# A two-half program ahead of the expert loop, with the query and key transposes as fp32r matmuls

**Profiler page.** One profiled execution on the slowest core, in us unless ns is written; L12 is line 12 of the kernel. 1 busy time (PEld: TensorE's weight loads), 2 busy tenths in 40 slices (PEclk: granted clock), 3 DMA queues, 4 the chain that ended last, 5 costly groups with the idle time before them and its releaser, 6 DMA issues.

```text
span 373.7 us, 5506 instructions
## 1 busy us (share of the span) xinstructions
PE 301.3 (81%) x1516; PEld 223.4 (60%) x1516; DVE 293.6 (79%) x737; ACT 204.3 (55%) x389; POOL 69.2 (19%) x67
## 2 busy tenths in 40 slices
PE   4879689997799981296999999999999997692036
PEld 4545455654699831153788888888888884430025
DVE  4859948666799688869699999989898985558991
ACT  3222467885283257562666676666666663349820
POOL 6000549100030003201023222223222240000100
PEclk9976559999565696569799999999999999888558
DMA  5700000002300003000499778677767700000001
GB/s 146 204 1 2 0 0 2 3 3 58 168 0 3 0 0 85 1 0 2 114 227 206 181 185 177 165 185 179 166 158 190 171 2 0 0 0 0 0 1 58
DMA packets 34083, 28.42 MB, mean 76 GB/s; under 512 B 20419, under 2 KB 29647, under 8 KB 33936
## 3 DMA queue, kind: packets, MB, share of 16 engines
q1 hardware_dynamic: 34064, 28.19, 31.5%
HBM read 27.39 MB, written 0.79 MB: 75 GB/s over the span
## 4 chain that ended last, share of the span: by engine, by line
PE 59%; DVE 32%; ACT 4%; issue 3%; DMA 1%; DVEq 0%; ACTq 0%
PE PS L695 34%; PE PS L536 3%; PE PS L489 3%; PE PS L508 2%; DVE pmax L1635 2%; PE PS L809 2%; PE PS L523 2%; PE PS L794 2%; PE PS L739 1%; DVE BIG L1481 1%; PE PS L468 1%; PE PS L586 1%; ACT pexp L896 1%; DMA xt<-in_x_dram 1%; DVE BIG L1295 1%
## 5 line engine op out<-in xcount | busy, mean ns | idle before, releaser
L695 PE MATMUL PS<-hTs,wsplit 128*128 128x512 f32 x384 | 99.1, 394 | 0.0
L695 PEld LDWEIGHTS PS<-hTs,wsplit 128*128 128x128 f32 x384 | 72.0, 188 | 18.2 <-issue 0.8
L973 ACT ACTIVATE SQ<-PS 128x512 f32<-128x512 f32 (+1 forms) x66 | 39.4, 597 | 36.6 <-PE PS L695 34.4
L695 PE MATMUL PS<-qkT,wsplit 128*128 128x512 f32 x192 | 55.4, 398 | 1.1 <-DVE qkT L1587 1.0
L417 POOL TENSOR_TENSOR wsplit<-BIG,wsplit 128x384 fp32r<-128x384 f32 x32 | 32.9, 1029 | 122.1 <-ACT wsplit L1003 116.0
L1505 DVE TENSOR_TENSOR PS<-SQ,PS 128x512 f32<-128x512 f32 x62 | 42.9, 693 | 7.5 <-PE PS L695 7.3
L980 ACT ACTIVATE qkT<-PS 128x512 fp32r<-128x512 f32 x62 | 37.1, 598 | 14.9 <-DVE PS L1593 14.6
L1587 DVE TENSOR_TENSOR qkT<-PS,qkT 128x512 fp32r<-128x512 f32 x62 | 42.6, 687 | 2.4 <-ACT qkT L980 0.7
L1593 DVE TENSOR_TENSOR PS<-PS,BIG 128x512 f32<-128x512 f32 x62 | 42.8, 690 | 0.0
L695 PEld LDWEIGHTS PS<-qkT,wsplit 128*128 128x128 f32 x192 | 35.9, 188 | 10.3 <-DVE qkT L1587 2.1
L896 ACT ACTIVATE pexp<-PS 128x1024 f32<-128x1024 f32 x32 | 31.0, 1021 | 12.4 <-PE PS L523 12.3
(11 more groups left out here) (332 smaller groups left out, 514.0 us busy)
## 6 DMA issues: line engine op xcount, KB each, us to landing
BIG<-cw_dram SPq DMA_DIRECT2D x60, 256.0 KB, 3.9
BIG<-in_L_cond_W_dram SPq DMA_DIRECT2D x1, 2048.0 KB, 8.6
BIG<-in_L_ffn_We_gate_dram SPq DMA_DIRECT2D x32, 64.0 KB, 3.3
BIG<-in_L_ffn_We_up_dram SPq DMA_DIRECT2D x32, 64.0 KB, 3.0
BIG<-in_L_ffn_We_down_dram SPq DMA_DIRECT2D x32, 64.0 KB, 2.8
xt<-in_x_dram SPq DMA_DIRECT2D x1, 512.0 KB, 4.0
w_f<-in_L_cond_w_f_dram SPq DMA_DIRECT2D x2, 256.0 KB, 4.2
out_dram<-pexp SPq DMA_DIRECT2D x2, 256.0 KB, 2.4
```

The costliest lines, as they stand in the source:

```text
L695: m = T.matmul(dst, w[:, cw_, 0:n], x[:, cx, :], start=(start and i == 0), stop=(stop and i == 2), skip_group_check=skip)
L973: A.activation(sil[0:m, par, :], PS[0:m, par, :], ACT.Silu).then_inc(sem("silu_done"), 1)
```

**Starting point.**

| | before |
|---|---|
| median of 3 runs | 374.27 us |
| profiled execution, its own time | 375.54 us |
| span of the profile | 373.7 us |
| TensorE matmul busy | 301.3 us, 81% |
| VectorE busy | 293.6 us, 79% |
| ScalarE busy | 204.3 us, 55% |
| GpSimd busy | 69.2 us, 19% |
| mean granted TensorE clock | 0.836 |

**Task.**

```python
def layer0_cond(x, t_emb, ...):                    # D 128, H 16, FF 512
    sh_msa, sc_msa, g_msa, sh_mlp, sc_mlp, g_mlp = split(t_emb @ w_ada + b_ada, 6)
    xm = expmap0(layer_norm(logmap0(x)) * (1 + sc_msa) + sh_msa)
    q, k, v = (_to_heads(plin(xm, w, b)) for w, b in qkv)   # plin: expmap0(logmap0(x) @ w + b)
    attn = softmax(einsum('bhqd,bhkd->bhqk', logmap0(q), logmap0(k)) / sqrt(HD))
    out_h = expmap0(einsum('bhqk,bhkd->bhqd', attn, logmap0(v)))
    attn_out = plin(_from_heads(out_h), w_o, b_o)
    x = mobius_add(x, expmap0(g_msa * logmap0(attn_out)))
    xm = expmap0(layer_norm(logmap0(x)) * (1 + sc_mlp) + sh_mlp)
    ff = plin(plin(xm, w_f1, b_f1), w_f2, b_f2)    # 128 -> 512 -> 128
    return mobius_add(x, expmap0(g_mlp * logmap0(ff)))

def layer0_ffn(x, ...):                            # E 64, F 64, top 8 of 4 groups of 8
    tidx, tw = _gate(x, gate_w, gate_bias)
    y = sum over e of w_dense[:, e] * ((silu(x @ We_gate[e]) * (x @ We_up[e])) @ We_down[e])
    return y + silu(x @ Ws_gate) * (x @ Ws_up) @ Ws_down

def layer1_cond(x, ada_emb, ...):                  # W2: 128 -> 4 * 128 * 8, rank 8
    w = gelu(layer_norm(ada_emb) @ W1 + bias1) @ W2 + bias2
    a1, b1, a2, b2 = split(w, 4)
    mid = gelu(x @ base_down + (x @ a2) @ b2.T)
    return x + mid @ base_up.T + (mid @ b1) @ a1.T
# then the quantised feed-forward (128 -> 384 -> 128)
```

**Modification.** It acts on everything ahead of the expert loop. The attention is fed batch by batch: four qkv tiles, the head factors of the first half (4 tiles) and the split of batch 0 come before it, the rest is woven into its first groups. Query and key parts are kept as fp32r and transposed by an ordinary matmul with an fp32r identity. What follows attention is written as a list of steps for one half of the tokens; two such lists run alternately on TensorE, VectorE and ScalarE, in an order given by a table, the first half beginning inside the attention. The feed-forward's middle rows are gone: their squared norms come from a 128 by 128 Gram matrix of w_f1, made ahead of attention. The gates of the modulation are made as one small row block, stored, and loaded broadcast. The low-rank weights are made by 8 matmuls over 4 x 128 columns, and 4 for the bias, in place of 64 of 4 columns. The gyro addition's sums, before shared by GpSimd, ScalarE and VectorE, are VectorE operations with a row sum, but for one on ScalarE. Routing and mixing rows are also done by halves. The loop's and the tail's arithmetic are as before.

```diff
+        ident_r = sb("ident_r", [P, P], F32R)
...
+        FW = BIG1[:, 1, 0:KF * (2 * D + 1)].rearrange("p (k n) -> p k n", k=KF)
...
+        qkh = R32[:, 0:4 * TOK].rearrange("p (r k t h c d) -> p r k t h c d", r=2, k=2, t=TB, h=NH, c=4)
...
+        gram, fold0, gvec = GF[:, 0:D], GF[:, D:2 * D], GF[:, 2 * D:2 * D + 1]
+        fold1, bsq = GF[:, 2 * D + 1:3 * D + 1], GF[:, 3 * D + 1:3 * D + 2]
...
+        def qk_parts(b, k):
+
+
+            v = qkv[:, k, batch(b), :].rearrange("p t (h d) -> p (t h) d", d=HD).unsqueeze(2)\
+                .to_broadcast([P, W2, 2, HD])
+            parts = qkh[:, b % 2, k].rearrange("p t h c d -> p (t h) c d")
             return (v, parts[:, :, 0:2, :], parts[:, :, 2:4, :]) if k == 0 else \
                 (v, parts[:, :, 0:4:2, :], parts[:, :, 1:4:2, :])
 
...
+        QKT = {1: (4,), 2: (5,), 3: (6, 7), 6: (8, 9), 7: (10, 11), 9: (12,), 10: (13,), 11: (14, 15)}
+        BANK_X, BANK_Y = (6, 1), (7, 3)
...
+        WITH_GROUP = {6: ((0, 0.05),), 7: ((0, 0.4),), 8: ((0, 0.9),), 10: ((0, 1.05),), 11: ((0, 1.4),),
+                      12: ((0, 1.9),), 13: ((0, 2.9),), 14: ((1, 0.05), (0, 3.0)), 15: ((1, 0.9), (0, 3.1))}
+        BEHIND = (("half", 1, 1.9), ("half", 0, 3.9), ("half", 1, 2.9), ("half", 0, 4.3), ("fill", "cond"),
+                  ("half", 1, 3.2), ("half", 0, 4.9), ("half", 1, 3.9), ("half", 0, 5.3), ("half", 1, 4.3),
+                  ("half", 0, 5.9), ("half", 1, 4.9), ("half", 0, 6.9), ("fill", "low"), ("half", 1, 5.3),
+                  ("half", 0, 7.9), ("half", 1, 5.9), ("half", 0, 8.9), ("half", 1, 6.9), ("half", 0, 9.3),
+                  ("fill", "wq"), ("half", 1, 7.9), ("half", 0, 9.9), ("half", 1, 8.9), ("half", 0, 10.3),
+                  ("half", 1, 9.3), ("half", 0, 10.9), ("half", 1, 9.9), ("half", 0, 11.9), ("fill", "eff"),
+                  ("half", 1, 10.3), ("half", 0, 12.3), ("half", 1, 10.9), ("half", 0, 12.9), ("half", 1, 11.9),
+                  ("half", 0, 13.9), ("half", 1, 12.3), ("half", 0, 14.9), ("half", 1, 12.9), ("half", 0, 15.9),
+                  ("half", 1, 13.9), ("half", 0, 16.3), ("half", 1, 14.9), ("half", 0, 16.6), ("half", 1, 15.9),
+                  ("half", 0, END), ("half", 1, END))
...
+            def to(self, label):
+                while self.at <= label:
+                    self.at = next(self.parts, END + 1)
...
+            load(gatef, cw_dram[0:1, :].to_broadcast([P, TOK]), "ld_gates")
...
+            for k in range(KF):
+                m = T.transpose(PS[:, 5, k * P:(k + 1) * P], w_f1[:, k * P:(k + 1) * P], ident[:, :])
+            m.then_inc(sem("foldT_mm"), 1)
+            pe.wait_ge(sem("foldT_ready"), 1)
+            pe.wait_ge(sem("ld_f2"), 32)
+            pe.wait_ge(sem("nu_read"), 2)
+            for k in range(KF):
+                T.matmul(PS[:, 1, 0:2 * D + 1], FW[:, k, 0:D], FW[:, k, :], start=(k == 0), stop=(k == KF - 1))
+            for k in range(KF):
+                m = T.matmul(PS[:, 1, 2 * D + 1:3 * D + 2], FW[:, k, 2 * D:2 * D + 1].to_broadcast([P, P]),
+                             FW[:, k, D:2 * D + 1], start=(k == 0), stop=(k == KF - 1))
+            m.then_inc(sem("fold_mm"), 1)
...
                 for g in range(4):
-                    m = T.transpose(PS[:, qkT_bank(n), g * P:(g + 1) * P],
-                                    src[:, t, 4 * g:4 * g + 4, :, :].rearrange("p h c d -> p (h c d)"), ident[:, :])
+                    m = T.matmul(PS[:, qkT_bank(p), g * P:(g + 1) * P],
+                                 qkh[:, b % 2, k, i, 4 * g:4 * g + 4, :, :].rearrange("p h c d -> p (h c d)"),
+                                 ident_r[:, :], start=True, stop=True)
...
+            def half_parts(n):
+
+
+                xb, yb = BANK_X[n], BANK_Y[n]
+                yield 2
+                if n == 0:
+                    pe.wait_ge(sem("qkv_raw"), NT)
+                else:
+                    pe.wait_ge(sem("exp_done"), 2 * NGRP)
+                transposed(u, "oh_ready", 2 * n + 2, n, yb, "ohT_mm")
+                yield 3.05
+                pe.wait_ge(sem("ohT_ready"), n + 1)
+                pe.wait_ge(sem("ld_late"), LATE)
+                for t in range(HT):
+                    m = T.matmul(PS[:, yb, t * P:(t + 1) * P], uT[:, (HT * n + t) * P:(HT * n + t + 1) * P], w_o[:, :],
+                                 start=True, stop=True)
+                m.then_inc(sem("wo_mm"), 1)
+                yield 8
+                if n == 0:
+                    pe.wait_ge(sem("o_copied"), NGRP)
+                transposed(u, "u_ready", NT + HT * (n + 1), n, xb, "u2T_mm")
+                yield 9
+                pe.wait_ge(sem("uT_ready"), 2 * n + 4)
+                for t in range(HT):
+                    T.matmul(PS[:, yb, 4 + t:5 + t], uT[:, (HT * n + t) * P:(HT * n + t + 1) * P], gvec,
+                             start=True, stop=True)
+                pe.wait_ge(sem("squ_ready"), n + 2)
+                row_norms(n, yb, 0, "nu_mm")
+                T.matmul(PS[:, xb, :], gram, uT[:, cols(n)], start=True, stop=True).then_inc(sem("y_mm"), 1)
+                yield 10
+                pe.wait_ge(sem("z_ready"), n + 1)
+                for t in range(HT):
+                    m = T.matmul(PS[:, yb, 8 + t:9 + t], SQ[:, TOK + (HT * n + t) * P:TOK + (HT * n + t + 1) * P],
+                                 ones[:, 0:1], start=True, stop=True)
+                m.then_inc(sem("sums_mm"), 1)
+                for t in range(HT):
+                    m = T.matmul(PS[:, xb, t * P:(t + 1) * P], uT[:, (HT * n + t) * P:(HT * n + t + 1) * P], fold0,
+                                 start=True, stop=True)
+                m.then_inc(sem("f2_mm"), 1)
...
+                elif name == "low":
+                    pe.wait_ge(sem("ss_ready"), 1)
+                    T.transpose(PS[:, 0, 0:P], base_up[:, :], ident[:, :])
+                    T.transpose(PS[:, 0, P:P + NE], gate_w[:, :], ident[0:NE, 0:NE]).then_inc(sem("bup_mm"), 1)
+                    pe.wait_ge(sem("ss_ready"), 1)
+                    pe.wait_ge(sem("bias2_ready"), 1)
+                    pe.wait_ge(sem("ld_w2"), 16)
+                    pe.wait_ge(sem("o_copied"), NGRP)
+                    w2v = w2.rearrange("p (k d r) -> p k d r", k=4, r=R)
+                    for r in range(R):
+                        T.matmul(PS[:, 5, :].rearrange("p (k d) -> p k d", k=4), SS[:, r * P:(r + 1) * P], w2v[:, :, :, r],
+                                 start=(r == 0), stop=False, skip_group_check=True)
+                    for k in range(4):
+                        m = T.matmul(PS[:, 5, k * P:(k + 1) * P], bias2S[:, k, :], ident[:, :],
+                                     start=False, stop=(k == 3), skip_group_check=True)
+                    m.then_inc(sem("low_mm"), 1)
...
+            pe.wait_ge(sem("gf_ready"), 1)
             for grp in range(NGRP):
                 scores(2 * grp)
                 scores(2 * grp + 1)
+                if grp == 1:
+                    for t in (6, 7):
+                        pe.wait_ge(sem("qkv_raw"), t - 1)
+                        qkv_tile(t)
+                for p in QKT.get(grp, ()):
+                    qk_transposes(p)
                 if grp >= 2:
                     o_transposes(grp - 2)
                 if grp >= 1:
                     values(grp - 1)
+                for n, label in WITH_GROUP.get(grp, ()):
+                    halves[n].to(label)
+            o_transposes(NGRP - 2)
             values(NGRP - 1)
             o_transposes(NGRP - 1)
+            for item in BEHIND:
+                if item[0] == "fill":
+                    fill(item[1])
+                else:
+                    halves[item[1]].to(item[2])
...
-                        pe.wait_ge(sem("cw_ready"), 1 + turn * (n + 1))
+                        pe.wait_ge(sem("cw_ready"), 2 * n + 1 + turn)
+                    else:
+                        pe.wait_ge(sem("rep_ready"), 1)
                     if turn > 0:
-                        pe.wait_ge(sem("cwT_ready"), 2 * turn + n)
+                        pe.wait_ge(sem("cwT_ready"), 2 * (turn - 1) + n + 1)
                     for t in range(HT):
                         m = T.transpose(PS[0:parts, 6 + n, t * P:(t + 1) * P], src[:, HT * n + t, :], ident[:, :])
                     m.then_inc(sem("cwT_mm"), 1)
...
+            def gated_rows(k, n):
+
+                if n == 0:
+                    dve.wait_ge(sem("ld_gates"), 16)
+                dve.wait_ge(sem("ar_ready"), NT * k + HT * (n + 1))
+                step(V.tensor_tensor(wvc[:, half(n), :].rearrange("p (b i) d -> p b i d", b=2),
+                                     arc[:, half(n), :].rearrange("p (b i) d -> p b i d", b=2),
+                                     gates[:, 2 * n:2 * n + 2, k, :].unsqueeze(2).to_broadcast([P, 2, TB, D]), ALU.mult))
+
+            def gyro_sums(k, n):
+
+                s, src = st, (xt, x1c)[k]
+                for t in range(HT * n, HT * n + HT):
```

(123 more changed lines are left out.)

1192 lines of the change are left out of this document (581 added, 611 removed).

**Effect.** The edit cost 5.5% of the run time.

The changed kernel takes 395.64 us (median of 4 runs, 393.09 to 401.14) against 374.46 us before. The ratio is 1.0548, with a 95% interval from 1.0457 to 1.0638: slower by 5.5%. Executions in which the granted TensorE clock was disturbed are left out of every ratio here, and the changed kernels have more of them and scatter more than the kernel before (373.23 to 375.04 us), so medians are quoted with their range.

The account below looks back on a forecast made before the run. Ahead of the expert loop the prediction took one in-order VectorE chain, with TensorE at its joints, as the bound. Its sum was 374.3 - 13 + 3 + 2 - 2 = 364 us, range 353 to 374.

Parts of the forecast that it names:

- the attention stretch: 47 to 92 us, bound by TensorE: some 8 us of second-half VectorE work nearly fits beside 28.34 us; 3 us longer allowed.
- the stretch behind it: 92 to 177.8 us, bound by VectorE: its work goes from 70.4 to 83 us, the stretch to near 88 us.
- The start of attention: Ahead of attention: starting with one batch brings the first query and key transposes to about 31 us, 13 us earlier.
- The small operations: Behind attention: if 4 elements take as long as 8 (170 ns), about 100 more operations add 17 us on VectorE.
- the credit against it: Behind attention: the other half fills most of VectorE's 15 us of idle time, so the stretch grows only about 2 us.
- The fp32r transposes: In attention: single-pass fp32r transposes give some TensorE time back, counted within the 3 us longer allowed there.
- The mixing: Mixing transposes at 177.81 us, taking 5.47 us, lose their first half: 2 us back.
- strongest counter-case: Alternating halves do not hide waits: some 12 us idle on 83 us behind attention, attention grows 6 us; 377 us.

**Why the prediction was wrong.**

The prediction had 364 us, from 353 to 374, and gave slower a chance of 13%; 395.64 us were measured. Two terms of its sum failed, both on the side of the cost: the attention stretch, taken as 3 us longer, and the stretch behind it, taken as 2 us longer. Its picture of what VectorE pays for a small operation was right.

**The main cause.** Ahead of the expert loop the kernel is mostly a serial VectorE program. The change gave it more to do and took none of its idle time away. Up to the mixing transposes, where both kernels have done the same work, VectorE was busy for 133.4 us and idle for 44.4 us before (177.8 us), and busy for 154.2 us and idle for 46.2 us after (200.4 us). The added 20.8 us are nearly the whole delay of 22.6 us at that point. Such a sum alone proves no cause, but one run tests it behind attention: with 42 operations of the second half on 4 or 8 elements a row left out, that stretch took 94.1 us, where the change and three more kernels that leave it alone need 99.6 to 101.1 us, and the kernel went from 395.64 to 389.3 us. For the VectorE time added inside attention no run removed work; that it counts in the same way is argued. Why the idle time stayed is the second part of the cause: the waits removed ahead of attention (12.9 to 8.6 us) and behind it (16.1 to 15.1 us) came back inside it. There VectorE's idle time rose from 15.5 of 40.5 us to 22.6 of 61.3 us, as TensorE and ScalarE, which run their lists in order, had to wait for VectorE's and GpSimd's chains for the second half, and TensorE's waits in turn cost it its clock. With TensorE kept busy in those waits by useless matmuls the kernel took 386.77 us, 8.9 us less; VectorE's busy time was the same, 154.0 us, and its idle time 39.5 us.

**The start of attention: mechanism right, size nearly so.** The prediction had 13 us earlier; it came 10.5 us earlier (first exponential at 38.3 against 48.8 us). But it isn't a pure gain, since the second half's share is put off and not saved: put back ahead of attention, it moves the first exponential to 49.9 us, 1.1 us later than before the change.

**The attention stretch, allowed 3 us longer, took 20.8 us longer. This is the step that failed most.** The prediction added busy times: 8 us of new VectorE work next to 28 us in a stretch of 45 us "nearly fit". VectorE's busy time there rose by 13.7 us (25.0 to 38.75 us), and that it would still have fitted by its sum did not help. The runs show why.
- Every group of heads needs VectorE twice between matmuls (a copy, and a norm or another copy). A chain of dependent operations put between these delays them, whatever idle time VectorE has elsewhere. With the second half's rows and factors moved ahead of attention, the stretch fell from 61.3 to 52.6 us; with the first half's steps moved behind it, to 57.5 us. Neither made the kernel faster (400.2 and 402.71 us): the work was paid for where it went.
- The second half's queries and keys pass VectorE, GpSimd (two scalings of 1.05 us), ScalarE and GpSimd again. In ScalarE's list the copy waits for GpSimd ahead of an exponential, so TensorE stood still for 3.72 us at 60 us.
- After such gaps the granted clock is 0.50: four transposes took 1.12 us instead of 0.66 us, 16 value matmuls 1.94 us instead of 1.07 us. The mean clock over attention was 0.90 before and 0.82 after. Filling the gaps brought it to 0.91 and the stretch to 56.9 us. The Trainium skill, "TensorE: Matmul & The Clock Gate", section "What's actually happening", says that "the default state is throttled, and activity releases the throttle"; this run agrees.
- The transposes of queries and keys come two sets to a group in one PSUM bank, where before they came one set to a group. TensorE waited 5.8 us in attention for VectorE to empty the bank, 0.5 us before. No run put the old order back, so what this costs beyond those waits is open.

What is left is not settled. With both halves' work moved out, attention still took 53.9 us, 13.4 us above the old 40.5, but at a mean clock of 0.74 there and in an execution of 411.95 us. Groups were 4.1 us apart at 0.50 and 2.4 us at full clock, as before the change. Two other executions of that kernel took 399.91 and 400.77 us, and no trace of them is kept, so how long its attention takes at a good clock is not known. No run had all woven work out and the clock held at once.

**The small operations: right, and not offset.** The prediction said that an operation on half the width costs the same, and it nearly does: 162 ns on 4 elements, 167 ns on 8. It expected VectorE's busy time behind attention at 83 us; up to the mixing transposes 85.7 us were measured. What failed is the credit against it: "The other half now fills most of the 15 us in which it stood idle". The idle time there went from 16.1 to 15.1 us only, so the stretch took 100.8 us, not 88, and 12.3 us longer than before instead of 2. Two halves taking turns in one in-order list fill a wait only where the table places the other half's work exactly there, and each half still waits for its own transposes, copies and matmuls.

**The fp32r transposes gave nothing.** The prediction counted some TensorE time back for them. Four take 0.63 to 0.67 us in either form, and with the fp32 transposes restored the changed kernel took 392.84 us (391.93 to 394.95), no slower.

**The mixing: a right size by luck.** The prediction had 2 us back, since half of the mixing transposes would be done earlier. None was: all 24 stand behind the first experts in TensorE's list and run from 200.44 us, as the second half's routing ends. From there to the loop's last activation 3.6 us did come back, for other reasons: the transposes took 4.1 us at a granted clock of 1.00, 5.2 us at 0.50 before, and the sweep behind them 123.8 us in place of 126.3. Why the sweep got shorter was not looked into. TensorE also idled for 4.74 us ahead of the first experts at 193.18 us, since their products stand in VectorE's routing of the second half.

The prediction's strongest counter-case, 377 us, named the right mechanism (in-order lists, waits not hidden) and both places of it. It had 12 us of idle on 83 us of work behind attention, against the 15.1 and 85.7 us measured, and gave attention 6 us on top of the 3, against the 20.8 us measured.

**What to carry to other kernels.**

Splitting a serial chain of narrow operations in two doubles its price, since an operation on 4 elements costs nearly what one on 8 does (162 and 167 ns here); it pays only where it removes more idle time than it adds busy time, and both can be read off for the whole chain: here 20.8 us were added and the idle time rose by 1.8 us. Before weaving a chain into a stretch that another engine bounds, count the hand-overs per step of that stretch and not the idle share, and look for each wait that an in-order list puts in front of the bounding engine. When TensorE is made to wait, price the matmuls behind the gap at half the clock too.

**What the runs showed of the hardware that had not been expected.**

- Useless matmuls in front of TensorE's waits made the kernel 8.9 us faster in the median (395.64 to 386.77 us): in the changed kernel a gap of 3.72 us that ended at 63.9 us was followed by a granted clock of 0.50 (1.2 GHz) from 64 to 70 us.
- A VectorE operation with a row sum brings a second instruction, 83 ns each, for reading the sum: 287 + 83 ns for 128 elements a row.
- An fp32r matmul by an identity over 128 columns takes as long as the fp32 transpose: 0.66 and 0.67 us for four at full clock. The fp32 form is no slower, though an ordinary fp32 matmul of 512 columns took 0.93 us (3.70 us for four) and an fp32r one 0.26 us (1.55 us for six).
